# A gate step moved by one place behind the FFN's evacuation on VectorE, and small moves of the first chunks' places

## The diff under test

The gates' `side_a` was two VectorE operations in one place. Now its second operation (with the drain ahead of it) is a step of its own, `side_a2`. For all blocks but the first it stands at place 1 of the slot, where VectorE first emits the FFN's `add_part` for part 1 and the product of the unit before; in the first block it stays where it was. Besides, eleven entries of FIRST and the place of the first layer's bias shift move by one to three places.

```diff
 GATE = {
-    "gmax": (0, 0), "nm": (-1, 15), "side_a": (0, 0), "side_b": (0, 1), "side_b2": (0, 2), "side_c": (0, 4),
-    "exps": (0, 1), "fl": (0, 3), "rside": (0, 6), "ET": (0, 7), "fac": (0, 7),
+    "gmax": (0, 0), "nm": (-1, 15), "side_a": (0, 0), "side_a2": (0, 1), "side_b": (0, 1), "side_b2": (0, 2),
+    "side_c": (0, 4), "exps": (0, 1), "fl": (0, 3), "rside": (0, 6), "ET": (0, 7), "fac": (0, 7),
 }
 FIRST = {
-    "h": 16, "upd": 18, "hT": 36, "inter": 10, "arg": 8, "score": 8, "exp": 12, "hn": 29, "r": 31, "hhi": 37,
-    "hlo": 39, "hint": 22, "weigh": 15, "hout": 18, "state": 19, "h_stats": 21, "hs": 24, "x1": 24, "o_stats": 24,
-    "coef": 27, "norm": 21, "h_rstd": 21, "kg": 17, "decay": 15, "mask": 12, "v_in": 9, "x_res": 17, "res": 32,
+    "h": 16, "upd": 18, "hT": 36, "inter": 10, "arg": 9, "score": 11, "exp": 13, "hn": 30, "r": 31, "hhi": 37,
+    "hlo": 40, "hint": 22, "weigh": 15, "hout": 18, "state": 21, "h_stats": 21, "hs": 24, "x1": 24, "o_stats": 24,
+    "coef": 27, "norm": 21, "h_rstd": 21, "kg": 16, "decay": 15, "mask": 13, "v_in": 7, "x_res": 18, "res": 32,
     "b2": 32,
 }
 FIRST_GATE = {
...
-    "side_b": -2, "side_b2": -2, "side_c": 1, "exps": 4, "fl": 4, "rside": 7, "ET": 5, "fac": 4,
+    "side_a2": -2, "side_b": -2, "side_b2": -2, "side_c": 1, "exps": 4, "fl": 4, "rside": 7, "ET": 5, "fac": 4,
 }
-W1_SLOT, W2_POS, SHIFT_POS = 1, 77, 2
+W1_SLOT, W2_POS, SHIFT_POS = 1, 77, 3
...
                     n = gate_due("side_a", s, pos)
                     if n >= 0:
                         dve.tensor_scalar(g_x, g_m, m_m, None, ALU.mult)
+                    n = gate_due("side_a2", s, pos)
+                    if n >= 0:
                         dve.drain()
                         dve.scalar_tensor_tensor(out=g_x, in0=g_i, scalar=m_a, in1=g_x, op0=ALU.mult, op1=ALU.add)
```

## The program it belongs to

```python
log_f = jax.nn.log_sigmoid(fg)
cs = jnp.cumsum(log_f, axis=1)
log_D = where(mask, cs[:, :, None] - cs[:, None, :], -inf) + ig[:, None, :]
max_log_D = jnp.max(log_D, axis=-1, keepdims=True)
D_mat = jnp.exp(log_D - max_log_D)
C = qk * D_mat
h = (C / (maximum(|C.sum(-1)|, exp(-max_log_D)) + EPS)) @ vh
...
y = jax.nn.silu(layernorm(x) @ w1 + fc1_bias)
out = x + 0.5 * (y @ w2 + fc2_bias)
```

## The kernel as it stood

| | |
|---|---|
| time, median of 3 runs (lowest to highest) | 1759.11 us (1758.68 to 1760.87) |
| the profiled execution's own time, and its span | 1757.11 us, 1755.4 us |
| busy: TensorE, VectorE, ScalarE, GpSimd | 96%, 78%, 69%, 64% of the span |
| TensorE busy, 0 to 120 us | 78.2 of 120 us |
| TensorE busy, 480 to 580 us | 99.0 of 100 us |
| granted TensorE clock, 0 to 60, 60 to 120, 480 to 580 us | 0.83, 0.79, 1.00 |

### Profiler output for the unedited kernel

One profiled execution on the slowest core, in us unless ns is written; L12 is line 12 of the kernel. 1 busy time (PEld: TensorE's weight loads), 2 busy tenths in 40 slices (PEclk: granted clock), 3 DMA queues, 4 the chain that ended last, 5 costly groups with the idle time before them and its releaser, 6 DMA issues.

```text
span 1755.4 us, 37144 instructions
## 1 busy us (share of the span) xinstructions
PE 1681.9 (96%) x13668; PEld 1267.1 (72%) x13668; DVE 1367.4 (78%) x2993; ACT 1207.2 (69%) x2090; POOL 1124.7 (64%) x994
## 2 busy tenths in 40 slices
PE   6679899999999999999999999999999999999998
PEld 4456677777777777777777777777777777777776
DVE  4688887878788787878878788887878878787754
ACT  5657767777676766767677676767667677666654
POOL 2358776766667666665666667576666667666654
PEclk8879999999999999999999999999999999999999
DMA  4433231222213122121312212121221312111110
GB/s 142 151 109 121 91 115 61 73 67 80 78 43 109 49 67 85 59 93 49 109 44 72 85 49 96 56 92 49 84 85 37 103 61 70 59 61 61 43 48 25
DMA packets 100054, 133.11 MB, mean 76 GB/s; under 512 B 11441, under 2 KB 44273, under 8 KB 99873
## 3 DMA queue, kind: packets, MB, share of 16 engines
q1 hardware_dynamic: 99776, 130.63, 22.6%
q10 hardware_dynamic: 96, 0.10, 0.0%
HBM read 97.14 MB, written 33.55 MB: 74 GB/s over the span
## 4 chain that ended last, share of the span: by engine, by line
PE 63%; ACT 12%; DVE 10%; POOL 7%; issue 4%; DVEq 4%; DMA 0%; ACTq 0%; POOLq 0%
PE zpsum L1026 26%; PE ypsum L1009 21%; PE bank L1206 3%; POOL ybuf L473 3%; POOL ylo L456 3%; PE bank L1184 3%; ACT yhi L569 2%; DVE ybuf L792 2%; PE bank L1169 2%; PE bank L1092 2%; ACT rside L671 2%; PE bank L1124 2%; DVE gates L920 1%; DVEq L935 1%; ACT ybuf L555 1%
## 5 line engine op out<-in xcount | busy, mean ns | idle before, releaser
L456 POOL TENSOR_TENSOR ylo<-ybuf,yhi 128x512 fp32r<-128x512 f32 x256 | 336.8, 1315 | 423.3 <-ACT yhi L569 423.1
L1009 PE MATMUL ypsum<-hhi,w 128*128 128x512 f32 x1024 | 450.9, 440 | 22.5 <-DVE ybuf L781 16.1
L1026 PE MATMUL zpsum<-w2h,yhi 128*128 128x512 f32 x1024 | 402.2, 393 | 2.6 <-POOL ylo L456 2.6
L1009 PE MATMUL ypsum<-hlo,w 128*128 128x512 f32 x1024 | 403.4, 394 | 0.0
L1026 PE MATMUL zpsum<-w2l,yhi 128*128 128x512 f32 x1024 | 402.2, 393 | 0.0
L1026 PE MATMUL zpsum<-w2h,ylo 128*128 128x512 f32 x1024 | 400.9, 391 | 0.0
L473 POOL TENSOR_TENSOR ybuf<-ybuf,vhalf 128x512 f32<-128x512 f32 x256 | 331.7, 1296 | 23.6 <-DVE vhalf L781 19.8
L781 DVE SCALAR_TENSOR_TENSOR ybuf<-ypsum,s1c,ybuf 128x512 f32<-128x512 f32 x256 | 191.0, 746 | 160.7 <-PE ypsum L1009 94.6
L565 ACT ACTIVATE vhalf<-ypsum,s1c 128x512 f32<-128x512 f32 x256 | 176.0, 688 | 169.0 <-PE ypsum L1009 167.6
L555 ACT ACTIVATE ybuf<-ypsum,b1c,s1c 128x512 f32<-128x512 f32 x256 | 198.3, 775 | 126.2 <-PE ypsum L1009 86.5
L1009 PEld LDWEIGHTS ypsum<-hhi,w 128*128 128x128 f32 x1024 | 192.2, 188 | 118.6 <-issue 40.8
(11 more groups left out here) (176 smaller groups left out, 2614.8 us busy)
## 6 DMA issues: line engine op xcount, KB each, us to landing
vaug<-in_ctx_dram SPq DMA_DIRECT2D x64, 256.0 KB, 3.4
xres<-in_x_dram SPq DMA_DIRECT2D x64, 256.0 KB, 2.6
resid_scratch<-xres SPq DMA_DIRECT2D x64, 256.0 KB, 2.0
rin<-resid_scratch SPq DMA_DIRECT2D x64, 256.0 KB, 4.5
out_dram<-rin SPq DMA_DIRECT2D x64, 256.0 KB, 3.0
xin<-in_x_dram SPq DMA_DIRECT2D x60, 256.0 KB, 2.5
cin<-in_ctx_dram SPq DMA_DIRECT2D x60, 256.0 KB, 2.6
early_x<-in_L_ffn_fc_q_dram SPq DMA_DIRECT2D x16, 256.0 KB, 3.9
```

The costliest lines, as they stand in the source:

```text
L456: pool.tensor_tensor(ylo[:, (u - 1) % YD, :], ybuf[:, (u - 1) % 2, :], yhi[:, (u - 1) % YD, :].bitcast(F32), ALU.subtract).then_inc(ylo_re ...
L1009: last = pe.matmul(ypsum[k % 2][:, :], w1[:, k, j * P:(j + 1) * P], ht[:, n % 2, k, :], start=ht is hhi, stop=ht is hlo)
L1026: last = pe.matmul(zpsum[m][:, :], yt, wt[:, j, :], start=j == 0 and wt is w2h and yt.tensor is yhi[:, 0, :].tensor, stop=j == NJ - 1 and ...
```

## Forecast, written ahead of the run

TensorE was taken to bound the steady part, waiting mainly for VectorE's addition of part 1. From 1759.1 us, 8 us (steady part) and 1.5 us (opening) came off, giving 1749.6 us; expected 1750 us, range 1744 to 1756.5 us.

## Timing with the edit

The kernel needs nearly the same time, 0.32% more.

| | before | after |
|---|---|---|
| time, median (lowest to highest) | 1758.68 us (1757.71 to 1760.87), 7 runs | 1764.88 us (1763.34 to 1766.32), 7 runs |
| ratio, 95% interval | | 1.0032 (1.0022 to 1.0043) |
| span of the profiled execution | 1755.4 us | 1761.6 us |
| busy: TensorE, VectorE, GpSimd | 1681.9, 1367.4, 1124.7 us | 1686.3, 1371.8, 1129.5 us |
| first FFN matmul in the profile | 120.28 us | 122.02 us |

The kernel became slower by 6.2 us, 0.32%.

What follows compares the result with a forecast made beforehand.

Steps and rivals of the forecast that it cites:

- the addition of part 1 comes earlier: Steady gate blocks: with the moved step behind it, VectorE's addition of part 1 starts about 0.93 us earlier, covering TensorE's 0.80 us wait.
- VectorE's load is unchanged: Steady part: the moved step keeps its work and the gates' later steps stay in order, so VectorE's load stays the same.
- 13 waits of TensorE at 0.80 us each: Steady part, 13 blocks: part 3's matmul no longer waits for part 1's addition, a gain of up to 10.4 us.
- 2.4 us that would come back in TensorE's wait for ScalarE: Steady part: TensorE arrives earlier at its wait for ScalarE's evacuation of part 0; 2.4 us taken off, leaving 8 us.
- The opening: First chunks: ScalarE normalises the next x ahead of hn (0.81 us), perhaps 1.5 us gained over two or three chunks.
- The way to a slower kernel that was named: hn pushed back in four chunks delays the FFN's first unit; ScalarE's wait takes back the gates' gain: 1763 us; slower, chance 0.06.

## Review

### Why the prediction was wrong

The forecast was a gain of 9 us, to 1750 us (1744 to 1756.5 us); measured was a loss of 6.2 us, to 1764.88 us.

**The main cause.** TensorE makes each FFN unit in four parts, and part 3's matmul writes into the PSUM bank of part 1, so it waits until VectorE has added part 1. In each steady block of gates VectorE runs almost without a gap for over 10 us, and TensorE can go on with part 3 of the next unit only behind the addition that closes this run. The change put two of the gates' operations where GpSimd works without a gap, and they waited for it: the cast took 1.08 us on average in place of 0.23 us. The run grew from 10.68 to 11.11 us, and such a block took 0.41 us longer on average. The gate move alone, without the moves in the opening, took 1764.05 us against 1758.45 us before. With GpSimd's addition of the second bias cut to one column at just these places (which leaves that part of the result out), the same move gained 8.6 us (1754.69 to 1746.13 us).

**Right: the addition of part 1 comes earlier.** It was to start about 0.93 us sooner, and it did by 1.09 us (2.41 in place of 3.50 us behind the scan). The wait that it was to remove, of part 3's matmul of that unit, went in 12 of 13 blocks.

**The step that failed: "VectorE's load is unchanged".** The prediction counted the moved step as the same work in another place. Its length and its neighbour's depend on what GpSimd runs beside them: the moved step takes 0.35 us beside an idle GpSimd and 1.0 to 1.2 us beside a busy one, the cast 0.23 or 1.16 us. A row of the prediction had it: 1.01 us for the step in the steady part, where the same step of the first block, in the opening, took 0.35 us:

```profile
31.49 0.35 DVE L932 SCALAR_TENSOR_TENSOR gates<-gates,cmask 128x128 f32<-128x128 f32 x1
31.91 0.23 DVE L937 CAST gate_e<-gates 128x128 fp32r<-128x128 f32 x1
```

And the FFN's product on VectorE, now earlier too, brought forward GpSimd's subtraction that needs it (ylo), which closed the gap that the cast had used.

**The price was taken from the wrong place.** The sum was 13 waits of TensorE at 0.80 us each, less 2.4 us that would come back in TensorE's wait for ScalarE. What came back came in waits for VectorE, in the unit behind: 0.58 us at its part 1 (6.8 us in 12 times) and 0.42 us at its part 3. TensorE's wait for ScalarE hardly moved (2.5 to 2.4 us). Four arrangements show what sets the time there. Part 3's matmul of the next unit starts when both are done: VectorE's run (from the gates' scan to the addition of part 1 of the next unit) with that addition, and TensorE's own work since part 3 of the unit before.

| | run in one block | against before | that matmul starts, behind the scan | scan to scan, mean of 12 blocks, against before |
|---|---|---|---|---|
| before | 10.68 us | | 11.51 us | |
| gate move alone | 11.11 us | +0.43 us | 11.92 us | +0.41 us (1251.19 us in all) |
| before, short addition | 10.25 us | -0.43 us | 11.47 us | -0.31 us (1242.50 us) |
| gate move, short addition | 9.68 us | -1.00 us | 10.48 us | -0.94 us (1235.01 us) |

The closing addition takes 0.75 us, and a matmul that waited for it starts 0.05 to 0.08 us behind its end, so the run alone would allow the matmul at about 11.5, 11.9, 11.1 and 10.5 us. In the old order TensorE, held back until 4.30 us behind the scan, arrives at 11.47 us by its own work (7.17 us from part 3 to part 3, as read from the kernel with the short addition), so there the shorter run moved the matmul by 0.04 us only; most of that kernel's 0.3 us a block comes one unit later, at part 2 (16.48 in place of 16.77 us behind the scan). With the gate move TensorE goes on at 3.34 us and would arrive at 10.5 us: with the full addition the run decides, with the short one the two come out together. From there on this block keeps its lead or lag over the kernel before to within 0.1 us until the next gates.

By this reading an unchanged run would have gained nothing either: the run of 10.68 us keeps the matmul at 11.5 us, wherever the wait stands. No edit tests that, but one block of the change's own trace comes near it. There GpSimd has a gap, the run went from 10.48 to 10.55 us, a wait of 1.05 us turned into one of 1.26 us in the next unit, and the block took 102.32 in place of 102.29 us. So by the prediction's own premise, an unchanged load of VectorE, 1750 us was out of reach. The 8.6 us with the short addition came with a shorter run (10.25 to 9.68 us).

The Trainium skill, "SBUF — State Buffer", section "Who interferes with whom", says that VectorE shares one pair of SBUF ports with GpSimd, and that a VectorE instruction with two inputs in SBUF contends with a GpSimd instruction that reads SBUF. By the same section of the Trainium skill a cast or tensor_scalar in a two-port mode contends with GpSimd too, and the one that comes late waits for the whole of the other's instruction. The traces agree: the moved step (two inputs in SBUF) and the cast end 0.15 and 0.08 us behind GpSimd's instruction, while the additions of parts 1 and 3, with one input in PSUM, take 0.72 to 0.75 us in every block. In which mode the cast runs no trace shows.

**The opening.** The forecast had ScalarE normalise the next x ahead of hn and gain 1.5 us. The order did change, and x's normalisation followed VectorE's coefficient steps by 0.54 us less. But in the profile after, these steps themselves came 0.51 us later (53.59 in place of 53.08 us), so it started at 54.20 us in place of 54.23 us, and hn at 54.92 us in place of 53.51 us. Why they came later stays open. With the opening's moves alone the kernel took 1759.25 against 1758.45 us (ratio 1.0005, interval 0.9996 to 1.0014): the gain of 1.5 us is not there, and no loss is shown either. The first FFN matmul came 1.15 us later in that profile, but two other kernels, with the old places in the opening and the short addition, had it 0.98 and 2.37 us later, and stood 2.2 us apart already at 55 us, ahead of their first short addition at 91 us. Which of the ten places does what was not tried.

**The way to a slower kernel that was named** (hn pushed back, and ScalarE's evacuation taking back the gates' gain) was not what happened: TensorE's wait for ScalarE stayed at 2.4 us (2.5 us before), and the opening's moves alone showed no loss.

### What to carry to other kernels

When a wait of the busiest engine is to be removed, follow the engine that is waited for until its next real idle time. If it has none, ask what ends later, its run or the busiest engine's own work up to the same point. Where it is the run, only the run's length counts, and moving an instruction within it moves the wait. Before moving a VectorE instruction with its operands in SBUF, lay GpSimd's timeline beside it: an instruction that fits into GpSimd's gap can take a fifth of what it takes outside it (the cast, 0.23 and 1.16 us), and an earlier result may let GpSimd close the gap.

### What the runs showed of the hardware that was not expected

GpSimd is delayed as well. Its addition of the second bias (L463) took 1.33 us in the block before the change and 1.74 us after it, where it was issued while VectorE's product of two SBUF tensors was under way (506.19 to 507.10 us); the moved step then waited for the lengthened addition.

Even one column has a price: cut from 512 columns to 1, the addition still took 0.24 us in one kernel and 0.64 us in the other, the longer one again beside VectorE's product:

```profile
503.63 0.90 DVE L794 SCALAR_TENSOR_TENSOR ybuf<-ytanh,ybuf 128x512 f32<-128x512 f32 x1
```

```profile
503.95 0.64 POOL L464 TENSOR_TENSOR xres<-xres,b2h 128x1 f32<-128x1 f32 x1
```

The run of the kernel before holds more of this than the step that was moved. Its scan takes 1.54 us beside GpSimd, and 0.42 us in the opening, where GpSimd is idle at that time; the step L947 takes 1.12 us, and 0.34 us there. Together that is 1.9 us a block, over four times what the change lost. What a block would gain with GpSimd out of their way was not tried.

```profile
30.03 0.42 DVE L920 TENSOR_TENSOR_SCAN gates<-gates,small 128x128 f32<-128x128 f32 x1
...
32.64 0.34 DVE L947 TENSOR_SCALAR lside<-gates,cmask 128x128 fp32r<-128x128 f32 x1
```

```profile
510.08 1.12 DVE L947 TENSOR_SCALAR lside<-gates,cmask 128x128 fp32r<-128x128 f32 x1
```
